# Attention in two score passes of 128-row products, with the maxima as contraction rows

## The edit

A pair is now worked in 16 steps, and each step has two parts. The first pass (`pe_p1`) makes 128 queries by 1024 keys only for their maximum and runs 20 steps ahead (`LEAD`). The second pass (`pe_s2`) makes the scores the other way round, 128 keys by 512 queries, so that the exponentials are written as the product with V needs them. Both passes contract over 128 rows: 64 of Q and K, two that hold the negated maximum (as a high and a low part, against ones), 16 that add the constant term of the keys far to the left, and zeros. The product with V has 128 output rows: 64 of V and 64 of ones, whose result is the sum of the probabilities; ScalarE inverts it by logarithm and exponential. The keys far to the left meet a second copy of V with another relative row added. The key tiles near the diagonal come first in a pair, and small transposes of them (`sp_near`) give the band. K, Q, the extra rows and both copies of V are written to DRAM in the projection stage and read back pair by pair. 36 of the 64 weight sums move into the projection stage. GpSimd's part on the bands is gone, and its weight rounding, three to a pair, begins at pair 9. The diff is cut to the parts that carry this; lines taken out are mostly left out.

```diff
--- before.py
+++ after.py
...
+NPT = 16
...
+    def tern_at(self, n, j):
+        return n > W_PB and j < 3 and 3 * (n - W_PB - 1) + j < 64
...
+    def order(self, b):
+        near = self.near(b)
+        return near + [u for u in range(NT) if u not in near]
...
+    def bands(self, b, u):
+        return [t for t in range(4) if abs(4 * b + t - u) <= 1]
...
+    def av_items(self, g):
+        n, i = g // 16, g % 16
+        out = []
+        if i == 5 and n < NP:
+            out = [16 * n, 16 * n + 1]
+        elif i == 6 and n < NP:
+            out = [16 * n + 2, 16 * n + 3]
+        elif i >= 7 and n < NP:
+            out = [g - 3]
+        elif i <= 2 and n:
+            out = [g - 3]
+        return out
...
+    def av_parts(self, b, u):
+        kinds = []
+        for t in range(4):
+            tt = 4 * b + t
+            kinds.append(u + 2 if tt <= u else 18 + u - (4 * b - 1) if tt == u + 1 else u)
+        parts, t0 = [], 0
...
+        for r in range(32):
+            nb, p = r // 8, r % 8
+            e.wait_ge(s["proj_act"] if r % 2 == 0 else s["proj_dve"],
+                      self.on_act(r) if r % 2 == 0 else self.on_dve(r))
+            e.dma_start(out=self.k_d[p * 128:p * 128 + 128, nb * 512:nb * 512 + 512],
+                        in_=self.kst[:, r % 8 * 512:r % 8 * 512 + 512]).then_inc(s["k_out%d" % (r // 4 % 2)], 16)
+        e.wait_ge(s["a_out"], 16)
...
+            e.wait_ge(s["proj_dve"], self.on_dve(68 + 2 * tt + 1))
+            for kind in range(2):
+                o = (tt % 3 * 2 + kind) * 8 * WIN
+                e.dma_start(out=bass.AP(self.vl_d if kind else self.v_d, tt * WIN,
+                                        [[NT * WIN, 128], [128 * NT * WIN, 8], [1, WIN]]),
+                            in_=self.vst[:, o:o + 8 * WIN].rearrange("p (a c) -> p a c", c=WIN)
+                            ).then_inc(s["v_out%d" % (tt % 3)], 16)
...
+    def pe_m(self, e, m):
+        s, k = self.sem, self.k_m[m]
+        self.p2_free(e, k)
+        e.wait_ge(s["mm"], 3 * (m + 1))
+        for t in range(4):
+            x = e.matmul(self.p2(k)[:, t * 128:(t + 1) * 128], self.mcol[:, t * 128:(t + 1) * 128],
+                         self.ident[:, :], start=(t == 0), stop=(t == 3))
+        x.then_inc(s["p2"], 1)
...
+    def pe_p1(self, e, g):
+        s = self.sem
+        m, j = g // 16, g % 16
...
+            e.wait_ge(s["mx"], g - 1)
+        w0, w1 = self.window(tt)
+        lo, hi = 128 * tt - 32 + w0, 128 * tt - 32 + w1
...
+            c0 = cc * 1024 + h * 512
+            lo_c, hi_c = max(lo, c0), min(hi, c0 + 512)
+            o = self.pss[g % 2]
+            x = e.matmul(o[:, h * 512:h * 512 + 512], self.qm[:, q:q + 128],
+                         self.kb[:, self.kbt(m, hp) + c0:self.kbt(m, hp) + c0 + 512],
+                         start=True, stop=lo_c >= hi_c)
+            if lo_c < hi_c:
+                cb = m % 2 * CBW + 96 + (hp * 4 + t) * CB + lo_c - (128 * tt - 32)
+                x = e.matmul(o[:, lo_c - cc * 1024:hi_c - cc * 1024], self.ident[:, :],
+                             self.cbuf[:, cb:cb + hi_c - lo_c], start=False, stop=True)
+        x.then_inc(s["p1"], 1)
...
+    def pe_s2(self, e, g, hp):
...
+        u = self.order(b)[i]
+        self.p2_free(e, k)
...
+        o, near = self.p2(k), self.bands(b, u)
+        kt, q = self.kbt(n, hp) + u * 128, self.qmt(n, hp)
+        x = e.matmul(o, self.kb[:, kt:kt + 128], self.qm[:, q:q + 512], start=True, stop=not near)
+        for t in near:
+            tt = 4 * b + t
+            cb = n % 2 * CBW + 96 + (hp * 4 + t) * CB + 128 * (u - tt) + 32
+            c = 96 if u > tt else 0
+            x = e.matmul(o[:, t * 128 + c:t * 128 + 128], self.cbuf[:, cb:cb + 128],
+                         self.ident[:, c:128], start=False, stop=(t == near[-1]))
...
+    def pe_av(self, e, a):
+        s, n, i = self.sem, a // 16, a % 16
+        b = n // 8
...
+                e.wait_ge(s["nrm"], 2 * n - 1 + hp)
+            e.wait_ge(s["p2_act"], self.k_s[a, hp] + 1)
+            pt = (2 * a + hp) % NPT * 512
+            for j, (t0, t1, slot) in enumerate(self.av_parts(b, u)):
+                vt = (n % 2 * 22 + slot) * WIN + hp * 64
+                x = e.matmul(self.av(hp)[:, t0 * 128:t1 * 128], self.vb[:, vt:vt + 128],
+                             self.pt[:, pt + t0 * 128:pt + t1 * 128], start=(i == 0 and j == 0), stop=False)
...
+    def act_exp(self, e, g, hp):
+        s, k, x = self.sem, self.k_s[g, hp], 2 * g + hp
+        if x >= NPT:
+            e.wait_ge(s["av"], x - NPT + 1)
+        if hp == 0 and g % 16 == 8:
+            e.wait_ge(s["wta"], 16 * self.n_wta[g // 16])
+        if hp == 0 and g % 16 == 11:
+            e.wait_ge(s["wtb"], 16 * self.n_wtb[g // 16])
+        e.wait_ge(s["p2"], k + 1)
+        e.activation(self.pt[:, x % NPT * 512:x % NPT * 512 + 512], self.p2(k), AF.Exp).then_inc(s["p2_act"], 1)
...
+    def act_norm(self, e, n, hp):
+        s = self.sem
+        c, d = slice(64 - 64 * hp, 128 - 64 * hp), slice(64 * hp, 64 * hp + 64)
...
+        e.activation(self.lnt[c, :], self.av(hp)[c, :], AF.Ln).then_inc(s["ln"], 1)
+        e.wait_ge(s["ln"], 2 * n + hp + 1)
+        e.activation(self.rc[d, :], self.lnt[c, :], AF.Exp, scale=-1.0).then_inc(s["rc"], 1)
...
+    def dve_max(self, e, g):
+        s = self.sem
+        e.wait_ge(s["p1"], g + 1)
+        c = g // 16 % 2 * 16 + self.mx_col(g % 16)
+        e.reduce_max(self.mxc[:, c:c + 1], self.pss[g % 2][:, :], axis=AX).then_inc(s["mx"], 1)
...
+    def dve_m(self, e, m):
+        s = self.sem
+        e.wait_ge(s["mx"], 16 * (m + 1))
+        e.tensor_reduce(self.nm[:, :], self.mxc[:, m % 2 * 16:m % 2 * 16 + 16].rearrange("p (t c) -> p t c", c=2),
+                        axis=AX, op=ALU.max, negate=True).then_inc(s["mm"], 1)
...
+            e.wait_ge(s["p2"], self.k_m[m - 1] + 1)
+        hi = bass.AP(self.mcol, 0, [[512, 128], [64, 8]])
+        e.tensor_copy(hi, self.nm[:, :]).then_inc(s["mm"], 1)
+        e.wait_ge(s["mm"], 3 * m + 2)
+        e.tensor_sub(bass.AP(self.mcol, 1, [[512, 128], [64, 8]]), self.nm[:, :], hi).then_inc(s["mm"], 1)
...
+    def dve_mrow(self, e, m):
+        s, k = self.sem, self.k_m[m]
+        e.wait_ge(s["p2"], k + 1)
+        q = self.qmt(m, 0)
+        e.tensor_copy(self.qm[64:66, q:q + 512], self.p2(k)[64:66, :]).then_inc(s["m_dve"], 1)
...
+    def sp_vb(self, e, m):
+        s, b, p = self.sem, m // 8, m % 8
+        sem, v, w = s["vb_in%d" % (m % 2)], m % 2 * 22 * WIN, p * 128
+        n = 4 * b + 2
+        e.dma_start(out=self.vb[:, v:v + n * WIN], in_=self.vl_d[w:w + 128, 0:n * WIN]).then_inc(sem, 16)
+        e.dma_start(out=self.vb[:, v + n * WIN:v + 18 * WIN],
+                    in_=self.v_d[w:w + 128, 4 * b * WIN:NT * WIN]).then_inc(sem, 16)
+        v += 18 * WIN
...
+    def sp_near(self, e, n, i):
+        s, b = self.sem, n // 8
+        u = self.near(b)[i]
+        sem = s["wta"] if i < 3 else s["wtb"]
+        for hp in range(2):
+            x = 2 * (16 * n + i) + hp
+            e.wait_ge(s["p2_act"], self.k_s[16 * n + i, hp] + 1)
+            for t in self.bands(b, u):
+                tt = 4 * b + t
+                r0, r1, w = (0, 128, 32) if u == tt else (96, 128, 0) if u < tt else (0, 32, 160)
+                o = ((n % 2 * 2 + hp) * 4 + t) * WIN + w
+                c = x % NPT * 512 + t * 128
+                e.dma_start(out=self.pw[:, o:o + r1 - r0], in_=self.pt[r0:r1, c:c + 128],
+                            transpose=True).then_inc(sem, 16)
...
+    def sp_uout(self, e, n):
+        s = self.sem
+        e.wait_ge(s["wta"], 16 * self.n_wta[n])
+        e.wait_ge(s["wtb"], 16 * self.n_wtb[n])
...
+        for hp in range(2):
+            e.dma_start(out=bass.AP(self.u_d, (n % 2 * 2 + hp) * USLOT + 127,
+                                    [[LP, 128], [128 * (LP + 1), 4], [1, WIN]]),
+                        in_=bass.AP(self.pw, (n % 2 * 2 + hp) * 4 * WIN, [[16 * WIN, 128], [WIN, 4], [1, WIN]])
+                        ).then_inc(s["u_out"], 16)
...
+    def sp_ut(self, e, n):
+        s = self.sem
+        e.wait_ge(s["u_out"], 32 * (n + 1))
+        if n:
+            e.wait_ge(s["ctx"], 2 * n)
+        for hp in range(2):
+            for blk in range(2):
+                o = (hp * 2 + blk) * 512
+                e.dma_start(out=self.ut[:, o:o + 512],
+                            in_=bass.AP(self.u_d, (n % 2 * 2 + hp) * USLOT + blk * 128, [[LP + 1, 512], [1, 128]]),
+                            transpose=True).then_inc(s["ut%d" % hp], 16)
...
+        e.wait_ge(s["kc_in"], 96)
+        e.wait_ge(s["z_set"], 1)
+        for m in range(2):
+            e.wait_ge(s["k_out%d" % m], 64 * 4)
+            e.wait_ge(s["q_out%d" % m], 128 * 2)
+            e.wait_ge(s["g_out%d" % m], 64)
+        for m in range(3):
+            self.sp_qm(e, m)
+        for m in range(2):
+            self.sp_kb(e, m)
+        for m in range(3):
+            e.wait_ge(s["v_out%d" % m], 32 * ((NT - m + 2) // 3))
```

(309 more changed lines are left out.)

691 lines of the change are left out of this document (301 added, 390 removed).

## The computation

```python
    Q = (x @ Wq.T).reshape(B, S, H, dk)      # S 2048, H 16, dk 64
    K = (x @ Wk.T).reshape(B, S, H, dk)
    V = (x @ Wv.T).reshape(B, S, H, dk)
    rel_idx = jnp.clip(pos[None, :] - pos[:, None], -MAX_REL, MAX_REL) + MAX_REL
    rel_k = rel_k_emb[rel_idx]
    rel_v = rel_v_emb[rel_idx]
    scores = jnp.einsum('bihd,bjhd->bhij', Q, K) * inv_sqrt_dk
    scores = scores + jnp.einsum('bihd,ijd->bhij', Q, rel_k) * inv_sqrt_dk
    attn = jax.nn.softmax(scores, axis=-1)
    ctx = jnp.einsum('bhij,bjhd->bihd', attn, V)
    ctx = ctx + jnp.einsum('bhij,ijd->bihd', attn, rel_v)
    out = ctx.reshape(B, S, D) @ Wo.T + b_o
```

## Baseline

| What | Value |
|---|---|
| Time, median of 3 | 2693.85 us (2691.46 to 2712.01) |
| Profiled execution: span | 2695.4 us |
| TensorE busy (matmul) | 1681.5 us, 62% |
| VectorE busy | 1542.3 us, 57% |
| ScalarE busy | 1049.9 us, 39% |
| GpSimd busy | 983.4 us, 36% |
| DMA traffic | 340.64 MB in 691408 packets, of which 628153 under 512 B |
| Chain that ended last | TensorE 23%, GpSimd 22%, VectorE 17%, issue 12%, the SyncE queue 11%, DMA 9%, ScalarE 5% |

### One profiled run, no edit

The page is one execution under the profiler, slowest core; times in us unless marked ns, Lnnn a source line. Parts: engine busy times, 40 slices in busy tenths (PEclk is TensorE's granted clock), DMA queues, the critical chain, the costliest instruction groups (busy, mean ns, idle before and its releaser), DMA issues.

```text
span 2695.4 us, 26331 instructions; the slowest of 8 cores (2681.7 to 2695.4 us)
## 1 busy us (share of the span) xinstructions
PE 1681.5 (62%) x6418; PEld 604.0 (22%) x6418; DVE 1542.3 (57%) x2631; ACT 1049.9 (39%) x2076; POOL 983.4 (36%) x1310
## 2 busy tenths in 40 slices
PE   5994666667654555455564456655536686886865
PEld 2440111212111111111111112112222233333322
DVE  1134555566655554445554456655857777878782
ACT  0105666665554544445454445540003222232210
POOL 2002222223577777688877884332200000000000
PEclk9995555556555555555555556567768898898978
DMA  9207999997888889877888787777440010211112
GB/s 157 41 0 155 203 215 212 219 222 146 156 169 143 156 150 157 155 136 163 149 166 153 134 166 145 145 125 201 139 128 0 9 32 24 88 38 55 55 53 96
DMA packets 691408, 340.64 MB, mean 126 GB/s; under 512 B 628153, under 2 KB 648634, under 8 KB 690746
## 3 DMA queue, kind: packets, MB, share of 16 engines
q1 hardware_dynamic: 657082, 280.22, 50.6%
q0 software_dynamic: 34176, 58.74, 12.2%
HBM read 143.31 MB, written 52.96 MB: 73 GB/s over the span
## 4 chain that ended last, share of the span: by engine, by line
PE 23%; POOL 22%; DVE 17%; issue 12%; SPq 11%; DMA 9%; ACT 5%; DVEq 0%; POOLq 0%; ACTq 0%
SPq L676 9%; POOL wst L632 8%; POOL w L634 6%; PE pss L834 6%; DMA f_d<-fbuf 4%; PE pss L851 4%; DVE mx L470 3%; PE pss L254 3%; ACT p L421 3%; PE pss L329 3%; POOL pw L571 2%; DVE acc L975 2%; POOL pw L573 2%; PE pss L262 2%; SPq L688 1%
## 5 line engine op out<-in xcount | busy, mean ns | idle before, releaser
L470 DVE TENSOR_REDUCE mx<-pss 128x1 f32<-128x96 f32 (+8 forms) x752 | 638.7, 879 | 628.4 <-PE pss L329 390.3
L329 PE MATMUL pss<-kt,qt 64*128 64x512 bf16 x1024 | 523.5, 579 | 650.5 <-ACT p L421 513.0
L421 ACT ACTIVATE p<-pss,nb 128x96 bf16<-128x96 f32 (+8 forms) x752 | 622.9, 836 | 568.0 <-DVE nb L487 379.6
L834 PE MATMUL pss<-xqt,w1q 128*128 128x512 bf16 x1024 | 262.0, 415 | 102.8 <-DVE h L953 102.8
L329 PEld LDWEIGHTS pss<-kt,qt 64*128 64x128 bf16 x1024 | 87.1, 106 | 910.1 <-issue 894.5
L901 ACT ACTIVATE h<-pss,cb,cw 128x512 f32<-128x512 f32 x128 | 98.8, 776 | 420.8 <-PE pss L834 348.0
L851 PE MATMUL pss<-w2s,xq 128*128 128x512 fp8e4 x768 | 217.4, 394 | 27.1 <-DVE y L1023 13.0
L632 POOL TENSOR_SCALAR wst<-wst 128x1024 f32<-128x1024 f32 x64 | 233.1, 3643 | 0.6 <-ACT wst L456 0.2
L350 PE MATMUL psc<-pt,v 128*64 128x512 bf16 x1024 | 224.6, 587 | 9.5 <-DMA pt<-p 9.1
L634 POOL TENSOR_SCALAR w<-wst 128x1024 bf16<-128x1024 f32 x64 | 177.8, 2778 | 9.9 <-POOL wst L632 9.9
L834 PEld LDWEIGHTS pss<-xqt,w1q 128*128 128x128 fp8e4 x1024 | 104.3, 104 | 251.9 <-issue 155.8
(11 more groups left out here) (139 smaller groups left out, 2167.2 us busy)
## 6 DMA issues: line engine op xcount, KB each, us to landing
wst<-w_in SPq DMA_DIRECT2D x128, 512.0 KB, 4.9
w2s<-w2q_d SPq DMA_DIRECT2D x32, 512.0 KB, 3.7
f_d<-fbuf POOLq DMA_DIRECT2D x64, 192.0 KB, 6.4
cbuf<-f_d POOLq DMA_DIRECT2D x64, 192.0 KB, 4.6
u_d<-pw POOLq DMA_DIRECT2D x64, 192.0 KB, 6.4
xr<-x_in SPq DMA_DIRECT2D x16, 512.0 KB, 4.0
x_d<-xr SPq DMA_DIRECT2D x16, 512.0 KB, 2.6
y<-x_d SPq DMA_DIRECT2D x16, 512.0 KB, 7.9
```

The lines of the kernel that those rows point to most:

```text
L329: m = e.matmul(o[:, bk * 512:bk * 512 + 512], self.qt[hs, p * S + t * 128: p * S + t * 128 + 128], self.kt[hs, p * S + c0: p * S + c0 + 51 ...
L421: a = e.activation(self.p[:, n % 3 * S + c0: n % 3 * S + c1], self.pss[j % 3][:, c0 % 1024: c0 % 1024 + c1 - c0], AF.Exp, bias=self.nb[:, ...
L470: r = e.reduce_max(mx[:, col:col + 1], self.pss[j % 3][:, c0 % 1024: c0 % 1024 + c1 - c0], axis=AX)
L834: m = e.matmul(self.f1bank(f), self.w1q[:, kc * DH + hc * 128: kc * DH + hc * 128 + 128], self.xqt[:, kc * S + b * 512: kc * S + b * 512 + ...
```

## Expected

The prediction took the loop of scores and softmax, 32 pairs of heads, to bound the kernel where the change acts. Its terms summed to 2,694 - 330 + 40 = 2,404 us; it predicted 2,400 us, range 2,200 to 2,680.

## On the chip

New time over old: 1.1234, so slower.

| | Before | After |
|---|---|---|
| Median (4 runs each) | 2695.74 us | 3027.20 us (3021.74 to 3031.86) |
| Ratio | 1 | 1.1234, 95% interval 1.1188 to 1.1281 |
| Profiled span | 2695.4 us | 3030.3 us |
| First attention product to the first of the output projection | 201.6 to 1836.4 us | 298.7 to 2173.7 us |
| TensorE / VectorE / ScalarE / GpSimd busy | 1681.5 / 1542.3 / 1049.9 / 983.4 us | 1796.8 / 1431.0 / 1034.5 / 328.8 us |

The kernel is 12% slower. The 334.9 us between the two profiled spans fall into four parts. Attention starts 97.1 us later (298.7 against 201.6). The first score product of the second pass stands at 345.9 us, 47.2 us more: 19.5 us of relative terms and their way through DRAM, of which the kernel before has 13.0 too (its first score product is at 214.6 us), and then 27.7 us in which the first pass runs alone.

A forecast was written before the change was run, and what follows sets the result against it.

The forecast's parts named there:

- perhaps 30 us: SyncE's issue time a pair in the attention loop, an estimate for some 24 small transposes and 16 transfers.
- a pair of 40 us: Attention loop after the change: 40 us a pair, where a pair before took 54 us in mid-stage.
- the sum: Whole kernel: 2,694 - 330 + 40 = 2,404 us, with the 32 pairs at 1,280 us in all against 1,610.
- eight large transposes: Attention loop: the change removes eight large transposes a pair; ScalarE had waited in part for transposes of the probabilities.
- TensorE's clock would rise: Attention loop: the granted clock rises from 0.53, but not fully; a stage with TensorE busy at 73% has 0.85.
- The second score pass: TensorE in the attention loop: 96 products of 512 columns a pair, near 24 us at full clock and 48 at half.
- The rival: Attention loop and staging: 55 us a pair and 80 us of staging give 2,924 us; slower by over 1%, chance 0.12.
- a clock that stays at half: TensorE in the slower case: the clock stays at half and TensorE alone needs 48 us a pair.
- two-bank handshakes: Attention loop in the slower case: together with small transposes they add 7 us a pair.
- Staging and lead: Before and at the start of attention: DRAM staging and the 20 steps of lead cost 40 us together.

## Looking back

### Why the prediction was wrong

**The main cause.** The kernel became slower because the 24 small DMA transposes of a pair (two heads and 512 queries, 32 pairs in all) are issued one after the other in the SyncE queue at about 1.2 us each, and ScalarE, and with it TensorE, stands behind them. Leaving out these transposes alone took the kernel from 3,027 to 2,415 us and a pair of the weight-rounding stretch from 55.2 to 35.7 us. Packing them into 12 issues with 2.67 times the bytes took it to 2,594 us, below the 2,696 us of the kernel before.

**What failed: the queue beside the engines.** The prediction sized the SyncE queue at "perhaps 30 us" a pair and set it beside TensorE, ScalarE and VectorE, as a fourth thing that runs in parallel under a pair of 40 us. Both halves were off. The transposes alone take 30.0 us; with 15 transfers and the four transposes of the band from DRAM (5 us), the queue issues for some 42 us a pair, and the waits for its own stores and for the last score product fill nearly all of the rest of the 55. And it isn't parallel: the queue waits for the last score product before it begins a pair's issues, and ScalarE stops halfway through a pair (between steps 8 and 9 of 0 to 15) until weight load and transposes are through. Of a measured pair of 54 us, 17 us are a standstill of ScalarE and TensorE. So the 32 pairs, for which the sum had 1,280 us, took 1,828; this is by far the largest miss.

That eight large transposes went saved the queue nothing. In the kernel before, 700 to 1300 us, one transpose of 128 by 2048 took 3.47 us (median) of the queue, and eight of them 28 us a pair; after, 24 small ones take 30 us, with under a tenth of the elements. The kernel before (shortest, median and longest issue in ns):

```profile
L676 SPq DMA_TRANSPOSE pt<-p x88: 1613/3468/9168, 699.2 to 1297.0; - x88
```

**What was right: the work and the clock.** The forecast said that TensorE's clock would rise and that the pair's work would take about 40 us. The clock went from 0.53 to 0.78 in the changed kernel and to 0.91 without the transposes, and the pair without them took 35.7 us. The second score pass, with which a pair has three sets of large products in place of two, didn't set the pair. Around a standstill the granted clock went from 0.87, in 26 us with TensorE busy 79%, to 0.59 in the 15 us of standstill from 1056 us on. The Trainium skill ("TensorE: Matmul & The Clock Gate", section "What's actually happening") says that the clock gate follows how busy TensorE has been recently; this stretch agrees. Over whole stages the busy share alone doesn't order the clocks, as the last section shows.

**The rival was named for the wrong reason.** The way to the slower side was put at 55 us a pair, and 55.2 us were measured, but it was ascribed to a clock that stays at half and to two-bank handshakes. The clock rose, and without the transposes both passes with all their handshakes fit in 36 us. That the two figures agree is chance.

**Staging and lead were mis-sized.** DRAM staging and the lead of 20 steps stood in the sum with 40 us. They measured 144.3 us: attention began 97.1 us later, and 47.2 us more went by until the second pass had its first score product. Of these, 13.0 us for the first relative terms stood in the kernel before as well. The 97.1 us have 33.4 us in which TensorE stands because the stores of K wait behind 81 us of zero stores in the same queue, 41.1 us in which it stands for the first Q loads behind the staging of V, and smaller stretches in between; the 47.2 us have 27.7 us of the first pass alone. With the zero stores moved behind those of K, attention began 28 us earlier.

**Where the time before the rounding went.** While ScalarE still sums the weights, in the pairs before the rounding begins, a pair took 68 us and not 55. ScalarE's sum in a step waits for a load that the queue issues in the same step, behind that step's transposes; that wait adds up to 208.7 us from 400 to 870 us:

```profile
ACT wst L721 <- DMA wst<-w_in: 208.7, 16, 21.0
```

Without the transposes these pairs fell to some 43 us.

### What to carry to other kernels

Count issues and not bytes in a queue that issues DMA transposes: take the queue's time per issue from the trace, multiply it by the issues per round, and lay the queue as one more engine beside the others, together with what waits for it and what it waits for. Pack neighbouring blocks into one issue, even if it moves bytes that nobody needs, as long as the DMA engines have room: here they were busy 47% before the packing and 73% after it. A load that a later step needs doesn't belong behind a train of issues. Here the profile named the load as the releaser, and moving the load alone gave back 95 us where leaving out the train gave 612.

### What the runs showed of the hardware

The time of a small transpose in the queue hardly depends on its size. Of the 346 of the kernel after between 800 and 1600 us, the third that are whole blocks of 128 rows have a median of 1.20 us and those of 32 rows 1.15 us, and one of 512 rows from DRAM is about as long. It isn't so for any size: one of 128 by 2048 took 3.47 us. First the near tiles, then the band from DRAM; the columns are the shortest, median and longest issue in ns:

```profile
L964 SPq DMA_TRANSPOSE pw<-pt x346: 1077/1188/2707, 805.8 to 1599.7; - x173
```

```profile
L995 SPq DMA_TRANSPOSE ut<-u_d x56: 1113/1231/2282, 854.1 to 1578.7; - x56
```

The near tiles' transposes land 2.4 us (median) after their issue. The Trainium skill ("DMA: Bandwidth & Descriptors", section "Anatomy of one DMA — SWDGE (gpsimd) path") says of another path, DMAs issued from GpSimd, that "the fixed cost is dominated by **completion latency**, not setup latency". For one transpose issued from SyncE this trace shows the two about even, 1.2 of the 2.4 us in the queue; in a train of 24 the times in the queue add up, to 30.0 us, and the landing comes once.

TensorE's busy share over a stage doesn't tell the clock by itself: 52% went with 0.53 before and 56% with 0.78 after, and from 400 to 800 us the kernel before was even busy 65% at 0.55. After, products contract over 128 rows and come in longer runs between the stops; which of the two lifted the clock wasn't isolated.

GpSimd's rounding of a weight block fell from 3.64 and 2.78 us for its two operations to 1.03 and 1.04 us. The change writes them with other operations (minimum and maximum against two constants, then an addition and a multiplication) and moves VectorE's load; which of these did it was not tried either.
